# New phases for the instruction order of every engine in a three-stream software pipeline (four-layer graph network, fp32)

**Profiler page.** The page is one execution under the profiler, slowest core; times in us unless marked ns, Lnnn a source line. Parts: engine busy times, 40 slices in busy tenths (PEclk is TensorE's granted clock), DMA queues, the critical chain, the costliest instruction groups (busy, mean ns, idle before and its releaser), DMA issues.

```text
span 1493.0 us, 30365 instructions
## 1 busy us (share of the span) xinstructions
PE 1410.5 (94%) x11637; PEld 1215.5 (81%) x11637; DVE 1111.5 (74%) x2694; ACT 907.4 (61%) x1648; POOL 383.3 (26%) x367
## 2 busy tenths in 40 slices
PE   7989999999999999999999999999999999998753
PEld 6778788888888888888888888888888888887652
DVE  4555678778787877878787877878787787878464
ACT  5555566666666666666666666666666666665432
POOL 4111212304231231413133141313214131321221
PEclk9999999999999999999999999999999999999875
DMA  4000000001010000001000000100000010000000
GB/s 168 1 29 1 29 2 15 29 15 29 1 42 0 14 28 14 28 0 42 0 14 28 14 28 0 42 0 14 28 14 28 0 42 0 24 4 1 15 15 14
DMA packets 29338, 30.41 MB, mean 20 GB/s; under 512 B 1808, under 2 KB 28176, under 8 KB 29296
## 3 DMA queue, kind: packets, MB, share of 16 engines
q1 hardware_dynamic: 28672, 29.43, 6.1%
q0 software_dynamic: 624, 0.40, 0.1%
HBM read 21.44 MB, written 8.39 MB: 20 GB/s over the span
## 4 chain that ended last, share of the span: by engine, by line
PE 85%; DVE 8%; ACT 3%; issue 2%; POOL 1%; DMA 0%; DVEq 0%; SPq 0%; ACTq 0%; POOLq 0%
PE psA L500 45%; PE psB L500 9%; PE psC L515 7%; PE psB L515 6%; PE psA L540 5%; PE psA L591 2%; PE psB L601 2%; PE psB L658 2%; PE psB L712 2%; PE psC L765 2%; ACT vbd L940 1%; DVE h_tok L1083 1%; PE psB L643 1%; DVE al L1048 1%; PE psC L601 1%
## 5 line engine op out<-in xcount | busy, mean ns | idle before, releaser
L373 POOL TENSOR_TENSOR hl<-tr,hh 128x512 fp32r<-128x512 f32 x96 | 122.6, 1298 | 425.3 <-ACT hh L850 425.3
L838 ACT COPY tz<-psA 128x512 f32<-128x512 f32 x96 | 56.5, 588 | 121.9 <-PE psA L500 121.9
L1053 DVE SCALAR_TENSOR_TENSOR tr<-tr,h 128x512 f32<-128x512 f32 x96 | 76.2, 804 | 55.0 <-ACT tr L846 54.8
L846 ACT ACTIVATE tr<-psA,bias_r 128x512 f32<-128x512 f32 x96 | 66.1, 688 | 70.6 <-PE psA L500 70.6
L1048 DVE TENSOR_TENSOR al<-psA,ah 128x512 fp32r<-128x512 f32 x96 | 62.2, 685 | 58.9 <-ACT ah L833 58.8
L861 ACT ACTIVATE th<-psA,bias_h 128x512 f32<-128x512 f32 x96 | 66.1, 689 | 57.6 <-PE psA L500 57.5
L1040 DVE TENSOR_TENSOR hl<-h,hh 128x512 fp32r<-128x512 f32 x96 | 63.4, 688 | 43.8 <-ACT hh L828 42.3
L1059 DVE TENSOR_TENSOR tz<-psA,tz 128x512 f32<-128x512 f32 x96 | 66.2, 690 | 32.4 <-PE psA L500 32.4
L380 POOL TENSOR_TENSOR ln_rsA<-ln_veA,minus_half 128x4 f32<-128x4 f32 x16 | 20.0, 1249 | 251.4 <-DVE ln_nmA L1101 251.4
L500 PE MATMUL psA<-hh,u3h 128*128 128x512 f32 x192 | 80.5, 419 | 3.9 <-DVE al L1048 3.8
L1065 DVE TENSOR_TENSOR th<-th,h 128x512 f32<-128x512 f32 x96 | 65.9, 686 | 20.4 <-ACT th L861 20.4
(11 more groups left out here) (231 smaller groups left out, 4546.6 us busy)
## 6 DMA issues: line engine op xcount, KB each, us to landing
x_in<-in_x_dram SPq DMA_DIRECT2D x16, 512.0 KB, 4.3
x_res<-in_x_dram SPq DMA_DIRECT2D x16, 512.0 KB, 3.5
out_dram<-y SPq DMA_DIRECT2D x16, 512.0 KB, 3.0
probs<-in_L_gnn_w_w_dram SPq DMA_DIRECT2D x2, 512.0 KB, 6.0
y<-in_L_gnn_w_qkv_dram SPq DMA_DIRECT2D x2, 384.0 KB, 10.5
probsT<-in_L_gnn_u_w_dram SPq DMA_DIRECT2D x2, 256.0 KB, 6.7
probsT<-in_L_gnn_w_w_dram SPq DMA_DIRECT2D x1, 512.0 KB, 8.0
pre<-in_L_gnn_Wv_dram SPq DMA_DIRECT2D x1, 256.0 KB, 8.7
```

What stands on the lines that cost most here:

```text
L373: nc.gpsimd.tensor_tensor(rhl[:, f, :], rh[:, f, :], rhh[:, f, :].bitcast(F32), ALU.subtract).then_inc(rhl_ready.s, 1)
L846: nc.scalar.activation(tr[:, f, :], psA[:, f, :], ACT.Tanh, bias=bias_r[:, f:f + 1], scale=0.5).then_inc(tr_ready.s, 1)
L1053: nc.vector.scalar_tensor_tensor(out=rh[:, f, :], in0=tr[:, f, :], scalar=1.0, in1=h[:, f, :], op0=ALU.add, op1=ALU.mult).then_inc(rh_read ...
```

**Old kernel.**

| | before |
|---|---|
| median of 3 runs | 1499.4 us (1494.91 to 1500.9) |
| profiled execution, its own time | 1494.91 us |
| span of the profiled execution | 1493.0 us |
| granted TensorE clock, mean of the span | 0.974 |
| PE busy | 1410.5 us (94%) |
| DVE busy | 1111.5 us (74%) |
| ACT busy | 907.4 us (61%) |
| POOL busy | 383.3 us (26%) |

**Computes.**

```python
# x: (128, 64, 256), adj: (64, 64)
def layer0(x, adj, ...):                       # stream A, three steps
    h = x
    for _ in range(3):
        a = einsum('nm,bmd->bnd', adj, h); av = concat([a, a])
        z = sigmoid(av @ w3.T + b3 + h @ u3.T + c3)
        r = sigmoid(av @ w4.T + b4 + h @ u3.T + c3)
        v = tanh(av @ w5.T + b5 + (r * h) @ u5.T + c5)
        h = (1 - z) * h + z * v
    return h
def layer1(x, adj, Wq, Wk, Wv):                # stream B, first half
    rel = adj.T * ((x @ Wq.T) @ (x @ Wk.T).T)
    return (rel / norm(rel, axis=2)) @ (x @ Wv.T)
def layer2(x, w_qkv, w_proj, ..., adj):        # stream B, second half, and C
    o = masked_softmax(q @ k.T * scale) @ v    # 8 heads of 32
    o = o @ w_proj + b_proj
    return o + layernorm(o) * gamma + beta
def layer3(x, W, a, beta, adj):                # stream C
    h = x @ W; e = leaky_relu(s1 + s2) * adj
    return elu(softmax(e) @ h + beta * h)
x = layernorm(x + layer0(x)); x = layernorm(x + layer1(x))
x = layernorm(x + layer2(x)); x = layernorm(x + layer3(x))
```

**Change tried.** Only the table `ORDER` changes; no chunk's body, wait or buffer does. Many phases are shifted without a change of sequence. Read as a cyclic order within a turn, these sequences change:

- TensorE: `products_s2` runs before `gate_w` 2 instead of behind it. In the first turn, `prep_b_low` runs before `turn_h` 0.
- VectorE: `stats_x` (layer norm statistics of stream A) runs behind `divide` and before `elu`, instead of before `turn_x`.
- ScalarE: `gate_u` 0 before `elu` instead of behind it; `gate_z` 0 before `normalise` 2; `turn_y` 1 before `gate_z` 1; `update` 1 before `normalise` 1.
- GpSimd: `product_q` (the addition of layer 2's beta) before `gate_r` 0 instead of behind `stats` 2.
- The loop boundary lies before `scores` 3 (TensorE), `neighbours` 2 (VectorE) and `turn_h` 1 (ScalarE), where it was behind `scores` 3, behind `turn_c` 1 and behind `turn_h` 1.

The diff, cut to the lines with these chunks (the lines carry others too):

```diff
--- before.py
+++ after.py
@@ -36,40 +36,40 @@
...
-    ("P", "prep_b_low", 0, (600, 0, 650, 0)), ("P", "prep_c", 0, (800, 804, 800, 0)),
...
-    ("A", "neighbours", 0, (260, 347, 275, 0)), ("A", "gate_u", 0, (320, 413, 0, 0)),
-    ("A", "gate_r", 0, (340, 434, 375, 538)), ("A", "gate_z", 0, (360, 543, 400, 0)),
...
-    ("A", "gate_z", 1, (680, 826, 775, 0)), ("A", "gate_w", 1, (700, 0, 0, 0)),
-    ("A", "gate_v", 1, (740, 869, 0, 0)), ("A", "turn_h", 1, (820, 956, 0, 0)),
-    ("A", "neighbours", 2, (860, 1065, 950, 0)), ("A", "update", 1, (0, 934, 875, 0)),
...
-    ("A", "gate_z", 2, (1060, 1152, 1075, 0)), ("A", "gate_w", 2, (1080, 0, 0, 0)),
...
-    ("A", "turn_h", 2, (1180, 0, 1175, 0)), ("A", "stats_x", 0, (0, 0, 1225, 1384)),
-    ("A", "normalise_x", 0, (0, 1456, 0, 0)), ("B", "turn_y", 0, (420, 500, 475, 0)),
...
-    ("B", "residual1", 0, (0, 0, 700, 0)), ("B", "turn_y", 1, (720, 847, 850, 0)),
-    ("B", "normalise_y", 0, (0, 782, 0, 0)), ("B", "product_q", 0, (760, 891, 0, 1692)),
...
-    ("B", "scores", 3, (980, 0, 0, 0)), ("B", "stats_y", 0, (0, 0, 725, 1076)),
...
-    ("B", "divide", 0, (0, 0, 1300, 0)), ("C", "turn_c", 0, (380, 478, 450, 0)),
...
-    ("C", "normalise", 1, (0, 913, 0, 0)), ("C", "turn_c", 1, (880, 1086, 975, 0)),
-    ("C", "products_s2", 0, (1100, 0, 0, 0)), ("C", "logits3", 0, (0, 0, 1125, 0)),
...
-    ("C", "mix3", 0, (1280, 0, 0, 0)), ("C", "elu", 0, (0, 1391, 1325, 1461)),
-    ("C", "normalise", 2, (0, 1521, 0, 0)), ("C", "stats", 2, (0, 0, 1425, 1615)),
...
+    ("P", "prep_b_low", 0, (560, 0, 700, 0)), ("P", "prep_c", 0, (800, 847, 900, 0)),
...
+    ("A", "neighbours", 0, (280, 369, 300, 0)), ("A", "gate_u", 0, (340, 413, 0, 0)),
+    ("A", "gate_r", 0, (360, 456, 425, 615)), ("A", "gate_z", 0, (380, 543, 450, 0)),
...
+    ("A", "gate_z", 1, (700, 869, 825, 0)), ("A", "gate_w", 1, (720, 0, 0, 0)),
+    ("A", "gate_v", 1, (760, 891, 0, 0)), ("A", "turn_h", 1, (840, 1021, 0, 0)),
+    ("A", "neighbours", 2, (880, 1086, 1025, 0)), ("A", "update", 1, (0, 934, 925, 0)),
...
+    ("A", "gate_z", 2, (1080, 1173, 1125, 0)), ("A", "gate_w", 2, (1120, 0, 0, 0)),
...
+    ("A", "turn_h", 2, (1200, 0, 1225, 0)), ("A", "stats_x", 0, (0, 0, 1350, 1384)),
+    ("A", "normalise_x", 0, (0, 1478, 0, 0)), ("B", "turn_y", 0, (440, 521, 525, 0)),
...
+    ("B", "turn_y", 1, (740, 826, 875, 0)), ("B", "residual1", 0, (0, 0, 750, 0)),
+    ("B", "product_q", 0, (780, 913, 0, 1538)), ("B", "normalise_y", 0, (0, 804, 0, 0)),
...
+    ("B", "scores", 3, (1020, 0, 0, 0)), ("B", "stats_y", 0, (0, 0, 775, 1076)),
...
+    ("B", "divide", 0, (0, 0, 1325, 0)), ("C", "turn_c", 0, (400, 500, 500, 0)),
...
+    ("C", "stats", 0, (0, 0, 575, 846)), ("C", "turn_c", 1, (900, 1108, 1050, 0)),
+    ("C", "products_s", 0, (0, 0, 950, 0)), ("C", "normalise", 1, (0, 956, 0, 0)),
+    ("C", "products_s2", 0, (1100, 0, 0, 0)), ("C", "logits3", 0, (0, 0, 1175, 0)),
...
+    ("C", "softmax3", 0, (0, 1304, 1250, 0)), ("C", "elu", 0, (0, 1434, 1400, 1461)),
+    ("C", "normalise", 2, (0, 1565, 0, 0)), ("C", "stats", 2, (0, 0, 1475, 1692)),
...
```

**Predicted.** The prediction took TensorE to bound the steady part. It summed 0 to -2 us from the ends and 0 to +4 us from the turns to no change: 1499.5 us, between 1492 and 1507 us.

**After the run.** Run time went up by 0.81%.

The change makes the kernel slower: 1511.32 us (median of 6 runs, 1508.07 to 1514.17) against 1500.05 us (1494.91 to 1500.93), a ratio of 1.0081 with a 95% interval of 1.006 to 1.0101. That is 11.3 us, above the forecast range of 1492 to 1507 us. The ratios with their intervals are estimates of their own and need not equal the quotient of the medians; the two differ by up to about 0.001.)

What follows compares the result with a forecast made beforehand.

Steps and rivals of the forecast that it cites:

- TensorE bounds the steady part, and an order can win little there: Between 200 and 300 us TensorE is busy 99.92 of 100 us; an order can win only its 82.5 us idle time.
- no change: Overall forecast: 1499.5 us, between 1492 and 1507 us; chance of staying within 0.5% 0.67.
- Moving the statistics of stream A on VectorE brings up to 1 us back: VectorE's stream A statistics go behind the division, bringing the high/low splits forward: at most 1 us back over the run.
- The wait for `al`: TensorE's wait at the third step, 2.4 us in 800 us; at most 1 us back over the run was expected.
- A late elu on ScalarE costs 0 to 4 us, through the projection: ScalarE's `elu` about 3.5 us later makes `cTl` late: up to 0.3 us wait a turn, 0 to 4 us over 13.
- The slip of VectorE's `gate_r`: On VectorE, `elu`, `gate_r` and `stats` behind ScalarE's later `elu` were to slip by 1 to 1.5 us.
- The wait forecast at the projection: `cTl` has 0.4 us of slack before its product; its slip was to add up to 0.3 us of wait a turn.
- GpSimd's addition of 2.41 us moves into a gap and holds nothing up: On GpSimd, the moved 2.41 us addition was to fit into a gap and hold nothing up.
- The end stays within 2 us: With streams B and C alone at the end, the 43.7 us of TensorE idle time there were to stay within 2 us.
- The strongest way to the other side: Slips add up through psC and `gate_z`: 0.8 us a turn, 10 us slower, 1510 us; chance of over 0.5% slower 0.16.

**Why the prediction was wrong.**

**The main cause.** A steady turn is counted here from the start of `mix3`, the last product of stream C. In every steady turn VectorE makes two products of 128x512 fp32 (`tr<-tr,h` of `gate_r` 0, both operands in SBUF; the pair) while GpSimd adds other SBUF operands (two additions of 128x512, one of 128x1024). While such an addition runs, the product stands still: alone it takes 0.69 us, in the changed kernel 1.07 and 1.78 us. The change moved `elu`, which feeds the additions, 1.8 us later (on ScalarE it now stands behind `gate_u`, and on VectorE behind the statistics), so both small additions fall on the two products instead of one addition on one product; the pair ends at 10.7 us after the start of mix3 instead of 9.0 us, the sum `tz` behind it at 11.3 us, and TensorE's `gate_w`, which started at 10.85 us, starts at 11.4 us (0.59 us more between the start of the transposes ahead of it and its own). The projection after it loses another 0.24 us, `mix3` and the others around it sum to about zero. A turn takes 87.24 instead of 86.42 us; in the profiles that is 10.5 us over 13 turns, and the medians of the times differ by 11.3 us. With GpSimd's additions cut to one column a tile, and every order and wait of the changed kernel kept, the products took 0.68 us each, the pair ended at 9.2 us and the turn took 86.34 us. So with `elu` late and no additions to wait behind, the pair ends only 0.2 us later than in the kernel before, in time for `gate_w`; the other 1.5 us of its slip are spent standing still.

**TensorE bounds the steady part, and an order can win little there: right.** TensorE ran at full clock (granted clock 1.00 from 200 to 300 us), over 99% busy, and no kernel that differs in order alone had a turn below 86.41 us, against 86.42 us before. (The forecast took a turn for about 84 us.) But the step from there to "no change" does not follow: a busy engine can still lose time, and the 13 turns lost 10.5 us.

**Moving the statistics of stream A on VectorE brings up to 1 us back: wrong.** The step weighed only what comes earlier (the high/low splits), not what comes later (`elu`, which now stood behind 2.1 us of statistics). With that move alone the kernel took 1507.16 against 1496.40 us, with a turn of 87.14 us. The wait for `al` that was to shrink, 0.3 us a turn, is gone from the changed kernel, but not through this move: with the move alone it stayed (2.6 us in 800 us), and with the statistics put back and the rest of the change kept it was gone. Which of the other parts removes it is open. What the move does bring is small: behind `mix3`, the first product of `gate_u` starts 0.15 us sooner (1.54 against 1.69 us), and half of that is left at the transposes ahead of `gate_w` (9.99 against 10.06 us).

**A late elu on ScalarE costs 0 to 4 us, through the projection: the step that failed.** The slip of VectorE's `gate_r` was forecast as 1 to 1.5 us, and its first product came 1.08 us later. The wait forecast at the projection, up to 0.3 us because `cTl` comes late, was met too: 0.24 us a turn, 3.1 us over 13 turns. What the sum lacked is a wait ahead of it: `gate_w` needs the sum `tz`, which stands behind the two products, and nothing was put down for it. It cost 0.59 us a turn, 7.7 us over 13 turns. It was missed because the products were taken at their usual duration; measured, the second one took 1.78 instead of 0.68 us and the end of the pair slipped by 1.7 us. With ScalarE's `elu` part alone moved the kernel took 1506.38 against 1497.14 us.

**GpSimd's addition of 2.41 us moves into a gap and holds nothing up: wrong as a reason, and luck in the changed kernel.** The gap was one of GpSimd's own queue; VectorE was making the two products in it. With this addition alone moved, and no instruction of another engine, the kernel took 1515.10 against 1497.14 us: the second product took 2.89 us and `gate_w` 0 started 1.0 us later. The Trainium skill, "SBUF — State Buffer", section "Who interferes with whom", says: "A DVE instruction with two SBUF inputs contends with a GpSimd instruction that reads SBUF". It calls this an exclusive lock and says that the order of issue decides who blocks. The trace agrees for the additions of 512 and more columns: each held-up product ends 0.55 us after an addition ends, an addition that comes second takes 1.74 instead of 1.29 us, and VectorE's sum with one operand in PSUM (`tz<-psA,tz`) keeps its 0.68 us beside the same additions.

**The three losses do not add.** Alone the three moves (the statistics on VectorE, `elu` on ScalarE, the addition on GpSimd) cost 10.8, 9.2 and 18.0 us, together 11.3 us. They act on the same two products: with `elu` late, the second product is waiting before the large addition can start, so that addition takes its turn behind it (it starts at 10.1 us, once the smaller addition is done) and adds next to nothing to the pair's end: 10.71 us with the large addition moved, 10.78 and 10.71 us in the two kernels where only `elu` or only the statistics moved. No run put that addition alone back in the changed kernel.

**The end stays within 2 us: right; the start was left out of the sum.** From the third mix3 from the end on, the run took 120.8 us before and 120.9 us after. The changed kernel reaches the first mix3 5.8 us later in the profiles (255.8 against 250.0 us), but three kernels with the unchanged preparation reached it at 252.0 to 253.3 us, so up to 3.3 us of this lie in the scatter of single profiles. Putting the order of the preparation back brought 2.4 us in the profile and nothing in the times. How much of the start belongs to the change stays open.

**The strongest way to the other side** was named as slips that add up to a stall of 0.8 us a turn through psC and `gate_z`, 10 us slower. Its size was met (0.82 us, 10.5 us) by luck: the loss lies at another place, `gate_w` and the projection, and comes from another mechanism. The products were priced as if the engines were independent, which the page of the kernel before already spoke against: its group `tr<-tr,h` had a mean of 804 ns, where the two other products of this operation and size, also with both operands in SBUF, stood at 692 and 693 ns and the sum `tz` at 690 ns:

```profile
L1053 DVE SCALAR_TENSOR_TENSOR tr<-tr,h 128x512 f32<-128x512 f32 x96 | 76.2, 804 | 55.0 <-ACT tr L846 54.8
...
L1059 DVE TENSOR_TENSOR tz<-psA,tz 128x512 f32<-128x512 f32 x96 | 66.2, 690 | 32.4 <-PE psA L500 32.4
```

**What to carry to other kernels.**

When an order of instructions changes, list for each engine what comes later, not only what comes earlier, and check each against the deadline of the engine that bounds the kernel: here 1.24 us of slack (the first half of `tz` was done at 9.61 us after the start of mix3, and `gate_w` started at 10.85 us) was used up by a slip of 1.7 us. A free slot on GpSimd is not free for a wide addition while VectorE works on two SBUF operands, and not for all work on one (below); a group whose mean duration lies above that of its equals (here 804 against 690 ns) is a sign that such a meeting takes place already. Where the bounding engine is 99% busy, compare the period of a turn, which showed 0.82 us that no busy share did. An estimate that matches the measured loss does not show that its mechanism is the right one: 0.8 us a turn stood in this forecast for another reason.

**What the runs showed of the hardware.**

- VectorE's products with two SBUF operands and GpSimd's wide SBUF additions exclude each other and take turns: a product takes 0.69 us alone, 1.55 and 1.78 us behind additions of 128x512 (1.3 us) and 2.89 us behind one of 128x1024 (2.4 us). For the last, the end of the pair was forecast at about 11.2 us from the start of mix3 and came at 11.22 us.
- GpSimd pays as well when it comes second: 1.74 us instead of 1.29 us for the second addition, 2.84 us instead of 2.40 us for the large one.
- The length of GpSimd's record does not tell whether it holds VectorE up. In a later step of the turn the same products meet a GpSimd instruction of 128x4 whose record is as long as that of a small addition, and keep their 0.69 us, in all 15 such meetings of the kernel before:

```profile
719.34 0.69 DVE L1053 SCALAR_TENSOR_TENSOR tr<-tr,h 128x512 f32<-128x512 f32 x1
720.63 0.69 DVE L1053 SCALAR_TENSOR_TENSOR tr<-tr,h 128x512 f32<-128x512 f32 x1 [0.60 <-ACT tr L846]
...
719.59 1.29 POOL L380 TENSOR_TENSOR ln_rsB<-ln_veB,minus_half 128x4 f32<-128x4 f32 x1 [3.99 <-DVE ln_nmB L1101]
```

- VectorE's operations that read one operand from PSUM (0.68 us) and the statistics, with a single SBUF operand (0.41 us), were not slowed beside GpSimd's additions. Another VectorE operation with a single SBUF operand was: `y<-y` (TENSOR_SCALAR, 128x512) takes 0.42 us and took 1.07 us at 1481.6 us of the kernel before, where it met an addition. The small `ln_veC<-ln_mvC`, of the same operation, took 0.28 us in the steady turns of the changed kernel, beside GpSimd's `hl<-tr,hh`, and 0.17 us in those of the kernel before. One SBUF operand is thus no safe sign. No run changed the operands of an operation, so what sets the two kinds apart is not shown.
